# Rounded projections beside each other in cross-attention, and an expert stage in three stretches of rounded work

**Trace summary.** One profiled execution on the slowest core, in us unless ns is written; L12 is line 12 of the kernel. 1 busy time (PEld: TensorE's weight loads), 2 busy tenths in 40 slices (PEclk: granted clock), 3 DMA queues, 4 the chain that ended last, 5 costly groups with the idle time before them and its releaser, 6 DMA issues.

```text
span 191.1 us, 4185 instructions
## 1 busy us (share of the span) xinstructions
PE 173.8 (91%) x1612; PEld 135.1 (71%) x1612; DVE 127.6 (67%) x375; ACT 114.5 (60%) x252; POOL 61.4 (32%) x121
## 2 busy tenths in 40 slices
PE   0389999889999999999999899798999999999993
PEld 0268868658778787787877658567866985797692
DVE  1433364795958959679577689879948955744642
ACT  2038695845976858769579584857167347604610
POOL 1331200893833707437435024332402220220010
PEclk9999999999999999999999999999999999999999
DMA  5999701002020010010000000000200030003003
GB/s 182 303 107 343 250 8 60 2 0 58 0 56 4 3 55 0 18 40 5 0 5 0 3 0 3 0 0 0 86 25 3 0 110 0 3 0 110 0 3 110
DMA packets 7617, 9.35 MB, mean 49 GB/s; under 512 B 957, under 2 KB 5782, under 8 KB 7598
## 3 DMA queue, kind: packets, MB, share of 16 engines
q1 hardware_dynamic: 7166, 8.56, 15.3%
q10 hardware_dynamic: 432, 0.53, 0.8%
HBM read 6.99 MB, written 2.10 MB: 48 GB/s over the span
## 4 chain that ended last, share of the span: by engine, by line
PE 81%; DVE 7%; ACT 6%; DMA 3%; issue 1%; SPq 0%
PE bank L243 56%; PE bank_s L243 20%; DMA ctx_sb<-in_ctx_t 3%; DVE p_sb L714 3%; PE bank L253 2%; ACT qbd L541 2%; DVE gc_lo L887 1%; DVE h2t_lo L824 1%; PE bank L389 1%; DVE g_sb L881 1%; ACT vbd L571 1%; ACT e_sb L578 1%; PE bank L408 1%; ACT cr_sb L632 1%; ACT h2t_hi L617 1%
## 5 line engine op out<-in xcount | busy, mean ns | idle before, releaser
L714 DVE TENSOR_SCALAR p_sb<-e_sb,e_cap 128x512 f32<-128x512 f32 x32 | 18.6, 602 | 23.7 <-ACT e_sb L578 23.3
L243 PE MATMUL bank<-ctx_sb,wk_sb 128*128 128x256 f32 x64 | 17.7, 424 | 8.1 <-DMA ctx_sb<-in_ctx_t 8.1
L541 ACT ACTIVATE qbd<-bank,bq_place,const_sb 128x256 f32<-128x256 f32 x30 | 14.6, 564 | 13.3 <-PE bank L243 13.3
L637 ACT ACTIVATE g_sb<-bank_s,vec_sb 128x512 f32<-128x512 f32 x16 | 11.0, 687 | 18.0 <-PE bank_s L243 18.0
L243 PEld LDWEIGHTS bank<-ctx_sb,wk_sb 128*128 128x128 f32 x64 | 12.6, 207 | 10.6 <-issue 8.1
L243 PE MATMUL bank_s<-qbd,kt_sb 64*128 64x128 f32 x256 | 18.6, 285 | 0.0
L571 ACT ACTIVATE vbd<-bank 64x128 f32<-64x128 f32 x64 | 13.9, 265 | 7.8 <-PE bank L243 7.5
L243 PE MATMUL bank<-wup_hi,gc_hi 128*128 128x256 f32 x64 | 18.2, 321 | 0.0
L578 ACT ACTIVATE e_sb<-bank_s 128x512 f32<-128x512 f32 x32 | 17.5, 604 | 1.3 <-PE bank_s L243 1.1
L243 PEld LDWEIGHTS bank_s<-qbd,kt_sb 64*128 64x128 f32 x256 | 15.5, 187 | 3.2 <-issue 2.5
L243 PE MATMUL bank<-ht_sb,wq_sb 128*128 128x256 f32 x64 | 15.2, 380 | 0.8 <-ACT ht_sb L535 0.8
(11 more groups left out here) (124 smaller groups left out, 387.1 us busy)
## 6 DMA issues: line engine op xcount, KB each, us to landing
ctx_sb<-in_ctx_t SPq DMA_DIRECT2D x8, 256.0 KB, 2.6
out_y<-y_sb SPq DMA_DIRECT2D x8, 256.0 KB, 2.1
x_sb<-in_x SPq DMA_DIRECT2D x1, 1024.0 KB, 12.5
x_sb<-in_x SPq DMA_DIRECT2D x2, 256.0 KB, 4.9
x_sb<-in_x SPq DMA_DIRECT2D x1, 512.0 KB, 10.0
wdn_sb<-in_wdn SPq DMA_DIRECT2D x1, 512.0 KB
wup_sb<-in_wup SPq DMA_DIRECT2D x1, 512.0 KB
wk_sb<-in_wk ACTq DMA_DIRECT2D x1, 256.0 KB, 3.5
```

Source lines behind the costliest of these rows:

```text
L243: return nc.tensor.matmul(o, w, m, start=first, stop=last)
L541: done = nc.scalar.activation(qbd[:, slot, hf, j, :], src, ACT.Identity, bias=bq_place[:, hf, j:j + 1], scale=place[:, j:j + 1])
L637: nc.scalar.activation(g_sb[:, m, :], b_d[m % 2][:, :], ACT.Gelu, bias=vec_sb[:, C_BD + m:C_BD + m + 1]).then_inc(g_ready, 1)
L714: V.tensor_scalar(p_sb[:, b, :, :, :].rearrange("p h j s -> p (h j s)"), e_sb[:, b % 2, :], e_cap[:, bass.ds(c * BPC + b, 1)], E_LO, ALU.m ...
```

**Old kernel.**

| | us |
|---|---|
| median of 3 runs (lowest, highest) | 192.45 (191.98, 194.0) |
| the profiled execution, its own time | 192.84 |
| its span in the profile | 191.1 |
| TensorE busy (share of the span) | 173.8 (91%) |
| TensorE weight loads | 135.1 (71%) |
| VectorE busy | 127.6 (67%) |
| ScalarE busy | 114.5 (60%) |
| GpSimd busy | 61.4 (32%) |
| TensorE's share of the chain that ended last | 81% |

**Computes.**

```
h = layernorm(x)
q, k, v = h @ Wq.T + bq, ctx @ Wk.T + bk, ctx @ Wv.T + bv      # 16 heads
p = softmax(clip(where(mask, q k / 4, -10000), -50, 50))
d = clip(rs, 0, 0.3) * ((p v) @ Wo.T + bo)
x = x + layernorm(d) * gamma + beta
t = layernorm(x)
probs = softmax(t @ gate_w.T);  rw, sel = top_k(probs, 2);  rw /= sum(rw)
combine[token, sel] = rw
hid = gelu(t @ wd[e].T + bd[e]) * combine[:, e]                 # 8 experts
out = x + sum_e(hid @ wu[e].T) + combine @ bu + shared_expert(t)
```

**Change tried.** The key, query and value projections of chunks 2 to 7 and the output projections of chunks 0 to 6 become three products of rounded parts each. VectorE splits the four weights in chunk 0; the moving data of each chunk is split by ScalarE, VectorE and GpSimd. The output and value projections move ahead of the second pair of weighings, the value tiles get two buffers, statistics of `x` are taken for several chunks at once, and the loads and first products are reordered. In the expert stage the transposes of `h2` alternate between PSUM banks, the four broadcast products of a group stand one behind the other on four different 32-row stretches of TensorE, and the projection back is one run of all four token tiles: shared expert first (f32), then the experts' hi parts, then their lo parts.

```diff
+XB = ((0,), (1,), (2, 3), (4, 5, 6, 7))
+XB_OF = {c: n for n, cs in enumerate(XB) for c in cs}
+DELTA_IN = {3: 0, 4: 1, 5: 2, 6: 3}
...
+        b_sg, b_gt, b_d, b_bc = banks[1], banks[2], banks[3:5], banks[5:7]
+
+        b_bc_of = [(*b_bc, *b_d)] * (NG - 1) + [(*b_bc, b_sg, b_gt)]
         b_u = (banks[7], banks[0])
-        b_ct = b_gt[0:NP * NE, 0:GR // 2].bitcast(bf16)
-        b_lt = b_gt[:, GR // 2:GR // 2 + TPG * NE]
-
+        b_ct = b_bc[0][:, 0:GR // 2].bitcast(bf16)
+        b_lt = b_gt[:, 0:TPG * NE]
+
+        def b_t2(c):
+            return b_gt if c % 2 else b_sg if c else b_t
...
             nc.sync.dma_start(xs[:, 0:TPC], xv[:, 0:TPC]).then_inc(x0_in, 16)
+            load_ctx(0)
             nc.sync.dma_start(const_sb[:, :], ident_d).then_inc(ident_in, 16)
-            load_ctx(0)
...
             for c in range(2, NCH):
-                sp.wait_ge(v_psum, c - 1)
+                if c < 4:
+                    sp.wait_ge(v_psum, c - 1)
+                else:
+                    sp.wait_ge(ctx_lo_ready, c - 3)
                 load_ctx(c)
...
+            def project_parts(dst, w_hi, w_lo, m_hi, m_lo, done_sem):
+                for m in range(KT):
+                    o, cols = dst[:, m * CH:(m + 1) * CH], slice(m * P, (m + 1) * P)
+                    for k in range(KT):
+                        matmul(o, w_hi[:, k, cols], m_hi[:, k, :], k == 0, False)
+                        matmul(o, w_hi[:, k, cols], m_lo[:, k, :], False, False)
+                        done = matmul(o, w_lo[:, k, cols], m_hi[:, k, :], False, k == KT - 1)
+                done.then_inc(done_sem, 1)
...
             def queries(c):
-                pe.wait_ge(ht_ready, c + 1)
                 pe.wait_ge(vbd_ready, c)
-                project(b_q, wq_sb, ht_sb, q_psum)
+                if c == 1:
+                    pe.wait_ge(ht_ready, 2)
+                    project(b_q, wq_sb, ht_sb, q_psum)
+                else:
+                    pe.wait_ge(ht_lo_ready, c - 1)
+                    project_parts(b_q, wq_hi, wq_lo, ht_hi, ht_lo, q_psum)
...
+                        else:
+                            matmul(o, hi[:, k, keys_of], wv_hi[:, k, :], k == 0, False)
+                            matmul(o, hi[:, k, keys_of], wv_lo[:, k, :], False, False)
+                            done = matmul(o, lo[:, k, keys_of], wv_hi[:, k, :], False, k == KT - 1)
...
             def project_out(c):
-                pe.wait_ge(ctxn_ready, c + 1)
+                pe.wait_ge(ctxn_hi_ready, c + 1)
                 if c:
                     pe.wait_ge(t_ready, c)
                 else:
                     pe.wait_ge(bias_ready, 1)
+                for t in range(TPC):
+                    o, tok = b_o[:, t * H:(t + 1) * H], slice(t * P, (t + 1) * P)
+                    for k in range(KT):
+                        matmul(o, ctxn_hi[:, k, tok], wo_hi[:, k, :], k == 0, False)
+                        matmul(o, ctxn_hi[:, k, tok], wo_lo[:, k, :], False, False)
+                    if t == 0:
+                        pe.wait_ge(ctxn_lo_ready, c + 1)
+                    for k in range(KT):
+                        done = matmul(o, ctxn_lo[:, k, tok], wo_hi[:, k, :], False, k == KT - 1)
+                done.then_inc(o_psum, 1)
...
                 scores(0, c % 2)
+                if c == 0:
+                    transpose_h(1)
                 if nxt:
                     keys(c + 1)
                     queries(c + 1)
                 else:
                     transpose_h2(0)
-                    project_out(c - 1)
-                    transpose_h2(1)
                 pe.wait_ge(vbd_ready, c + 1)
                 weigh(c, 0)
                 weigh(c, 1)
                 scores(2, c % 2)
-                if not nxt:
-                    shared_and_gates(0)
-                elif c:
-                    project_out(c - 1)
-                else:
+                if c == 0:
                     pe.wait_ge(attn_w_in, 16 * 4)
                     bias_through_wo()
+                if not nxt:
+                    transpose_h2(1)
+                if c:
+                    project_out(c - 1)
+                if nxt:
+                    values(c + 1)
+                else:
+                    shared_and_gates(0)
                 weigh(c, 2)
                 weigh(c, 3)
                 denominators(c)
                 if c + 2 < NCH:
                     transpose_h(c + 2)
-                if nxt:
-                    values(c + 1)
-                else:
+                elif not nxt:
                     logits_to_tokens(0)
...
+            def broadcast_combine(g):
+                pe.wait_ge(cr_ready, g + 1)
+                pe.wait_ge(ct_ready, g + 1)
+                if g < NG - 1:
+                    pe.wait_ge(g_ready, PM * (g + 1))
                 for m in range(PM):
...
+                    rows = slice(32 * m, 32 * m + NP * NE)
+                    done = matmul(b_bc_of[g][m][:, :], sel_sb[rows, :], cr_sb[rows, :])
+                done.then_inc(bc_psum, 1)
+
+            def shared_up(g):
+                pe.wait_ge(hs_ready, g + 1)
+                pe.wait_ge(ct_ready, g + 1)
+                if g:
+                    pe.wait_ge(out_ready, 2 * g)
+                else:
...
+                for half in range(2):
+                    for t in range(TPC):
+                        tok = half * CH + t * P
+                        nc.tensor.matmul(b_u[half][:, t * H:(t + 1) * H], hs_sb[0:ONES + 1, g % 2, tok:tok + P],
+                                         w5_sb[:, :], start=t == 0, stop=False, skip_group_check=True)
...
                 for m in range(PM):
...
+                    pe.wait_ge(gc_hi_ready, PM * g + m + 1)
+                    for o, tok in tiles:
+                        add(o, gc_hi[:, m, tok], wup_hi[:, m, :])
+                        add(o, gc_hi[:, m, tok], wup_lo[:, m, :])
+                pe.wait_ge(gc_lo_ready, (PM - 1) * (g + 1))
+                pe.wait_ge(gc_lo2_ready, g + 1)
+                for n, (o, tok) in enumerate(tiles):
+                    for m in range(PM):
+                        done = add(o, gc_lo[:, m, tok], wup_hi[:, m, :], m == PM - 1)
+                    if n % TPC == TPC - 1:
+                        done.then_inc(u_psum, 1)
...
             def mix(g):
                 nxt = g < NG - 1
                 down(g, 0)
                 down(g, 1)
                 if g == 0:
-                    project_out(NCH - 1)
-                if g:
...
                 if nxt:
                     transpose_h2(2 * g + 2)
+                    transpose_h2(2 * g + 3)
+                combine_to_rows(g)
+                down(g, 2)
                 if not nxt:
...
+                    broadcast_combine(g)
+                down(g, 3)
                 if nxt:
...
                     shared_and_gates(g + 1)
...
+                    broadcast_combine(g)
+                shared_up(g)
                 if nxt:
                     logits_to_tokens(g + 1)
...
+                experts_up(g)
...
             pe.wait_ge(wk_in, 16)
             first_keys()
             pe.wait_ge(ident_in, 16)
             transpose_h(0)
+            pe.wait_ge(wv_in, 16)
+            values(0)
             pe.wait_ge(wq_in, 16)
             first_queries()
-            pe.wait_ge(wv_in, 16)
-            values(0)
-            transpose_h(1)
...
+            def round_attention(c):
+                act.wait_ge(ctxn_ready, c + 1)
+                nc.scalar.activation(ctxn_hi[:, :, :], ctxn[:, :, :], ACT.Copy).then_inc(ctxn_hi_ready, 1)
...
                 exp(c, 0)
                 exp(c, 1)
-                if nxt:
-                    take_q(c + 1, (c + 1) % 2)
-                else:
-                    take_h2t(0)
-                    take_h2t(1)
-                exp(c, 2)
-                exp(c, 3)
+                if c == 0:
+                    take_ht(1)
+                else:
+                    round_attention(c - 1)
                 if c + 2 < NCH:
                     normalise(c + 2)
                 elif nxt:
                     normalise2(0)
                     normalise2(1)
-                else:
+                if nxt:
+                    take_q(c + 1, (c + 1) % 2)
+                else:
+                    take_h2t(0)
+                exp(c, 2)
+                exp(c, 3)
+                if nxt:
+                    take_k(c + 1)
+                    take_v(c + 1)
+                else:
+                    take_h2t(1)
                     take_logits(0)
                     normalise2(2)
-                if nxt:
-                    take_k(c + 1)
                 if c + 2 < NCH:
                     take_ht(c + 2)
-                if nxt:
-                    take_v(c + 1)
...
+            def rest_of_ht(c):
+                dve.wait_ge(ht_hi_ready, c - 1)
+                V.tensor_tensor(ht_lo[:, :, :].rearrange("p k t -> p (k t)"), b_t[:, :],
```

(128 more changed lines are left out.)

240 lines of the change are left out of this document (110 added, 130 removed).

**Predicted.** TensorE was taken to bound both stages, so shortening its queue shortens the run. Gains of 8.3 + 1 - 1 + 5 + 1 = 14.3 us, with some last-attention-chunk waits 15, gave 177.5 us, range 171 to 183.

**Effect.** The edit cost 5.8% of the run time.

The kernel with the change takes 204.25 us (203.51 to 204.96) against 193.13 us of the kernel before on the same chips: the ratio is 1.058, with a 95% interval from 1.050 to 1.066. It is slower by 11.1 us. The profiled execution has a span of 202.8 us against 191.1.

A forecast was written before the change was run, and what follows sets the result against it.

The forecast's parts named there:

- the 8.3 us for the rounded projections: Attention, chunks 0 to 7: 25 projections as three rounded products each save TensorE 0.33 us apiece, 8.3 us.
- a loss of 1 and a gain of 1: Chunk 0 loses about 1 us to four weight splits on VectorE; chunk 1 gains 1 from output and values moved ahead.
- a gain of 5: Expert stage: four side-by-side broadcasts save about 0.8 us a group, one long rounded stretch 0.5; 5 us over four groups.
- the stretch up to the first scores, put at 1: Start of the kernel: earlier loads and the reordered prologue give about 1 us.
- fits beside a chunk of 10.8 us, narrowly: Attention: splitting adds about 1 us of VectorE and 0.6 of ScalarE per chunk, said to fit beside TensorE's 10.8 us.
- gain of 0.5 us a group for the long rounded stretch: Expert stage: one long rounded stretch with fewer returns to f32 saves another 0.5 us a group.
- The rival: Splits make VectorE and GpSimd slow each other, over 12.5 us a chunk; broadcast-to-experts wait eats second-stage gain: 195 us; slower 0.04.

**Why the prediction was wrong.**

It forecast 177.5 us, 15 less; the kernel became 11 us slower. By stages of the span: chunks 2 to 7, where most of the 8.3 us for the rounded projections was to come, gained 4.0; chunks 0 and 1, put at a loss of 1 and a gain of 1, lost 8.5 together; the expert stage, put at a gain of 5, lost 9.3; the stretch up to the first scores, put at 1, gained 2.1. Its account of TensorE's work was right. What failed was the step by which the work given to the other engines "fits beside a chunk of 10.8 us, narrowly", and the sum had no entry for work that the diff moves from one stage into the other.

**The main cause: VectorE was filled up, and some of its work and GpSimd's now stands where TensorE waits for it.** The forecast gave VectorE about 1 us more per chunk, from the lengths of its passes alone. A chunk of attention had been 12.20 us of TensorE with 9.52 of VectorE beside it; it became 11.20 with 10.92. With GpSimd's two new subtractions per chunk left out, VectorE's instructions kept, VectorE had 9.15 us of work in a chunk: nearly 1.8 us a chunk are not added instructions but longer ones, because GpSimd runs beside them. In the whole run VectorE's busy time rose from 127.6 to 146.0 us, and the same 395 instructions took 136.2 without these subtractions.

The residual sums of chunks 4 and 5, made in attention before, stand in group 0 in the change, and those of 6 and 7 both in group 1. TensorE then waits for them, 4.9 and 4.8 us in groups 1 and 2, which take 24.7 and 24.2 us in place of 18.0 and 18.1: a loss of 12.8 us, more than the whole outcome. With the sums put back into attention both groups took 18.15 us. That alone gave the kernel only 2.6 us, 201.6, because attention and group 0 grew by about 10: the sums are no cheaper where they had been. In attention most of that growth was one chunk in which VectorE waited for GpSimd's coefficients; with that wait moved away two chunks grew by 2 us each instead, with VectorE busy nearly throughout. With the sums put back, GpSimd's work for the attention result moved ahead in chunk 1, its weight subtractions spread over three chunks and its two new subtractions still there, the kernel was at a ratio of 1.017 to the kernel before, chunks 2 to 5 at 50.9 us with VectorE busy 49.7 of them; without those two subtractions, all VectorE instructions kept, it took 186.0 us, a ratio of 0.973. The difference of these ratios is 4.4% of 192 us: about 8 us (5.7 to 11 by their intervals) hang on GpSimd's two subtractions. In the first of the two runs TensorE nowhere waited for GpSimd itself, so they act by way of VectorE. About 1 us of the difference lies ahead of the first scores, where these subtractions do not run.

**Projections: the mechanism and the size were right.** A rounded key projection was put at 1.50 us. It takes 1.52 (50.55 to 52.07 us in the trace of the kernel after) against 1.83 before. TensorE's own queue is 10.9 us per chunk with GpSimd's two subtractions left out, where 10.8 had been forecast. VectorE took 0.3 us of that back in a steady chunk and 1.5 in chunk 2, where a pair of caps took 3.78 us beside a weight subtraction of GpSimd's: chunks 2 to 5 gained 2.8 us in all, and not 5.3.

**Chunks 0 and 1: a loss of 1 and a gain of 1 were forecast; both lost, 4.0 and 4.5 us.** In chunk 1 the output projection was moved ahead, which the forecast counted as a gain without following who supplies it: TensorE waited 4.3 us for the rest of the rounded attention result. GpSimd's queue had it behind the coefficients of eight tiles, and these behind VectorE's statistics of eight tiles. With GpSimd's two items swapped chunk 1 took 11.1 us and the kernel 197.7. In chunk 0 ScalarE's normalising stood ahead of the placing of the queries, and the four weight splits on VectorE ahead of chunk 1's scores; moving the former back gave 1.7 us in chunk 0. TensorE then waited 2.5 us for the last of the splits; no run takes these away, so the rest of chunk 0's loss is argued.

**The expert stage: 5 us of gain were forecast.** TensorE's work per group did fall as forecast: from 17.9 to 16.7 us in groups 1 and 2, once the sums are back and the clock is full. The four broadcasts take 0.33 us together, where two took 0.53 before. But the expert weights now have to be ready before the third block, and TensorE waits 1.44 us for them in these groups even then: 18.15 us against 18.0. The forecast's gain of 0.5 us a group for the long rounded stretch had no entry for this wait, and the deferred sums, which the diff shows, were not in the sum at all. Group 3 gained 1.3 us. Group 0 gained 2.2, but only while the sums stand behind it: with them back in attention it took 23.3 us against 22.1.

So even the kernel of 186.0 us, without GpSimd's two subtractions, stays more than 8 us above the forecast: chunk 0 still loses 4.4 us there, and the expert stage gains about 1.5 in place of 5.

**The rival** was that VectorE and GpSimd slow each other, at over 12.5 us a chunk, and that a wait between broadcast and experts eats the gain of the second stage: 195 us. The first mechanism is what happened. Its place was not: the steady chunk stayed at 11.2, just above TensorE's own 10.9, and the cost appeared in chunk 2 and, by the sums that left attention, in the groups. With the sums back and the weight subtractions spread, chunks 2 to 5 were at 12.7 us each on average. TensorE did not wait between broadcast and experts; its waits in the groups stand ahead of the broadcast.

**The clock added to each long wait.** Behind the wait of 4.3 us in chunk 1, and behind the three waits in each of groups 1 and 2, the granted clock was 0.50, which is 1.2 GHz, for some microseconds of work; behind the single wait of 2.8 us in chunk 0 it stayed at 1.00. Behind the wait of chunk 1 the rest of the output projection and the values took 4.57 us (42.26 to 46.83); the same work in chunk 2 took 2.35 us (55.90 to 58.25). In groups 1 and 2 the first twelve products behind the waits took 4.81 and 4.48 us, in group 0 at the full clock 2.85. These stretches alone add 2.2 + 2.0 + 1.6 = 5.8 us. Counted by TensorE's busy time over the same instructions it is more: 13.90 us in chunk 1 against 10.95 with GpSimd's items swapped, 19.80 and 19.43 in the groups against 16.71 with the sums put back, 8.8 us in all. It goes with the waits: with the sums put back the clock of groups 1 and 2 was 1.00.

**What to carry to other kernels.**

When work moves off the bounding engine, add up the engine that receives it in the same stretch, with its instructions as long as they are beside their neighbours, and not as they are alone. Then look in the diff for what was moved between stages to make room: find its readers in the new place, and ask what stands before it in each in-order queue of its chain. Here the sums behind the expert parts cost 12.6 us in their groups (and 2.6 us of the kernel, as the place they had left was full), and a rest behind eight statistics 6.5 us of the kernel, where 25 rounded projections give 25 x (1.83 - 1.52) = 7.8 us.

**What the runs showed of the hardware.**

Some instructions of VectorE were slowed by GpSimd as if the two took turns. Two instructions of VectorE with two inputs in SBUF take 0.88 us as a pair. Beside one GpSimd subtraction of 1.58 us they take 1.91. Beside one of 2.37 us, in the run with the sums early and GpSimd's two subtractions left out, they take 3.25, which is 2.37 and 0.88 one after the other. GpSimd is slowed as well: the same subtraction took 1.26 us with VectorE idle (at 40.95 us in the kernel after). A pair of caps (one 128x512 f32 input in SBUF each) takes 1.91 us beside GpSimd and 0.97 with GpSimd's two subtractions left out. VectorE's statistics keep their 0.42 us each, and an addition with one input in PSUM keeps its 0.68 us, beside GpSimd or not:

```profile
82.30 0.68 DVE L819 TENSOR_TENSOR y_sb<-bank,wobv_sb 128x512 f32<-128x512 f32 x1
```

```profile
82.17 1.36 POOL L1102 TENSOR_TENSOR x_sb<-x_sb,beta_sb 128x512 f32<-128x512 f32 x1
```

The Trainium skill, page "SBUF — State Buffer", section "Who interferes with whom", says that a VectorE instruction with two inputs in SBUF contends with a GpSimd instruction that reads SBUF; the trace agrees, with 1.91 against 0.88 us. The same section of the Trainium skill says that one with at most one input in SBUF does not, outside the modes in which VectorE uses both its ports; the trace agrees for the addition, 0.68 us at 82.30 beside GpSimd and at 123.22 with GpSimd idle. No run here shows in which mode the caps ran.

Four products of 24 rows each, on four different 32-row stretches of TensorE, run at once (timeline of TensorE after):

```profile
127.90 0.39 PE L263 MATMUL bank<-cr_sb,sel_sb 24*128 24x512 bf16 x2
127.91 0.39 PE L263 MATMUL bank_s<-cr_sb,sel_sb 24*128 24x512 bf16 x2
128.23 1.99 PE L508 MATMUL bank<-w_sb,hs_sb 89*128 89x256 f32 x8
```

All four start within 0.01 us and the next work starts 0.33 us after the first.

In groups 1 and 2 the clock fell without one long wait: 2.20, 1.67 and 1.03 us in group 1, with two sets of four transposes between them, were followed by a granted clock of 0.50. The Trainium skill, page "TensorE: Matmul & The Clock Gate", section "HAM oscillation — how this bites in real kernels", tells of a kernel in which short bursts of products between waits bring the slower clock back each time; the trace agrees, with products 0.43 us apart behind the waits and 0.23 us apart later. The waits there are for transfers, here for other engines.
